# Cross-attention and routed experts: scores from keys folded through Wq, and the short-mask path written as one list of steps

### What does this kernel compute?

```python
q = split(layernorm(x) @ Wq + bq); k = split(ctx @ Wk + bk); v = split(ctx @ Wv + bv)
scores = einsum('bhqd,bhkd->bhqk', q, k) / 8
scores = where(mask, -inf, scores)               # True hides a key
x = x + merge(softmax(scores) @ v) @ Wo + bo
h = layernorm(x)
logits = h @ w_gate + b_gate
e, p = argmax(softmax(logits)), max(softmax(logits))
x = x + p * (relu(h @ W1[e] + b1[e]) @ W2[e] + b2[e])
```

### What does the change do?

The short path no longer projects queries. Wq is transposed and scaled, less its first row, and multiplied by the keys of each head (a fold), so that one 512-column product of the normalised rows with the folded keys gives the scores of 8 heads; the first column of the normalised rows is a constant 1 that carries bq. Keys and values are no longer zero-padded; products read the 64 rows of a head. The order of the short path is one written list of steps, with some drains moved between VectorE (.v) and ScalarE (.s). Masks and flag are computed first, and loads are reordered. The router's weights are centred by their column means, logits come from raw rows of x, scaled by the row's inverse deviation, and the transposes no longer wait for the normalisation. Routing runs over groups of 4, 2 and 2 tiles (before: 2, 2, 2, 1, 1), with ranks counted from all tiles before. Early expert tiles stand in the list, and the expert tiles stand inside each arm of the branch, with the test of the last tiles turned round (`used == i` leaves). The diff is 2,200 lines; its core:

```diff
-    ROUTED = [[QT * b + j for j in range(QT)] for b in range(B - 1)] + [[QT * (B - 1) + j] for j in range(QT)]
+    ROUTED = [[0, 1, 2, 3], [4, 5], [6, 7]]
...
+        SHORT_STEPS = """
+        keys_drain.s 0 | keys_drain.s 3 | keys_drain.s 1 | wq_turn 0 | wq_turn 1 | x_statistics 0 | mask_bias
+        x_power 0 | x_normalise 0 | bias_column | keys_drain.s 2 | wq_drain 0 | fold 0 | x_turn 0 | wq_drain 1
+        fold_drain.s 0 0 | fold 1 | fold_drain.v 0 1 | fold 2 | fold_drain.s 1 1 | fold_drain.s 2 0 | x_drain.v 0
+        fold_drain.v 1 0 | fold_drain.s 2 1 | x_statistics 1 | score 0 | fold 3 | values 0 | max 0 | fold_drain.s 3 0
...
+        max 14 | turn_drain.s 12 | score 15 | choose 1 | max 15 | exp 14 | rank 1 | multiply 13 | rank_drain 1 | turn 13
+        vo 3 | inverse 14 | gates 1 | turn_drain.s 13 | multiply 14 | vo_drain.v 3 1 | vo_drain.s 3 0 | exp 15 | turn 14
+        out 12 | early_slots 0 | turn_drain.v 14 | early_turn 0 | out 13 | early_slots 1 | inverse 15 | early_turn 1
+        early_turn_drain 0 | x1 6 | early_slots 2 | place 1 | late_constants | multiply 15 | early_turn_drain 1
+        early_hidden 0 | early_stage 1 | early_relu 0 | out 14 | turn 15 | turn_drain.v 15 | early_turn 2
+        row_statistics 6 | early_hidden 1 | out 15 | x1 7 | early_result 0 | scatter 1 0 | early_relu 1 | h_T 2
+        row_statistics 7 | h_drain.s 2 | ln2 2 | early_result 1 | logits 2 | h_power 2 | early_stage 2 | early_finish 0
+        early_finish 1 | choose 2 | early_turn_drain 2 | gates 2 | scatter 1 1 | early_hidden 2 | rank 2 | rank_drain 2
+        place 2 | counts | early_relu 2 | early_result 2 | late_table | early_finish 2 | scatter 2 0 | scatter 2 1
+        """
...
+                def turn_queries(i):
...
+                    for c in range(4):
+                        m = 4 * i + c
+                        last = pe.transpose(turn_bank[i][:, c * P:(c + 1) * P], wq_sb[:, m * P:(m + 1) * P], ident[:])
...
+                def fold(i):
...
+                    for c in range(2):
+                        for r in range(2):
+                            rows = slice(r * DH, (r + 1) * DH)
+                            last = pe.matmul(fold_bank[i][r][:, c * KEYS:(c + 1) * KEYS], wq_T[rows, 2 * i + c, :],
+                                             k_T[rows, 2 * i + c, :], start=True, stop=True)
...
+                def outer_values(b):
...
+                                last = pe.matmul(vo_bank[r][c * TAIL:(c + 1) * TAIL, i * D:(i + 1) * D],
+                                                 v_T[rows, 2 * i + c, b * TAIL:(b + 1) * TAIL], wo_sb[rows, 2 * i + c, :],
+                                                 start=True, stop=True)
...
+                    pe.matmul(bank[:].rearrange("p (h w) -> p h w", w=TAIL), ident_bf[:],
+                              mask_bias[:, j, 0:TAIL].unsqueeze(1).to_broadcast([P, BANK // TAIL, TAIL]),
+                              start=True, stop=False, skip_group_check=True)
+                    pe.matmul(bank[:].rearrange("p (r m w) -> p r m w", r=2, w=TAIL), normed_T[:, n * P:(n + 1) * P],
+                              folded[:, :, 4 * g:4 * g + 4, b * TAIL:(b + 1) * TAIL],
+                              start=False, stop=True, skip_group_check=True).then_inc(short["score"], 1)
...
+                dve.scalar_tensor_tensor(out=wg_centred[:], in0=out_bank[:, 0:E], scalar=-1.0 / D, in1=wg_sb[:],
+                                         op0=ALU.mult, op1=ALU.add).then_inc(router_centred, 1)
...
+                    last = dve.scalar_tensor_tensor(out=logits[:, t, :], in0=bank[:, j * E:(j + 1) * E],
+                                                    scalar=token_rows[:, t, RSTD:RSTD + 1], in1=bg_wide[:, 0, :],
+                                                    op0=ALU.mult, op1=ALU.add)
...
+            with pe.If(flag == 1):
+                short_attention()
+                finish()
+            with pe.Else():
+                full_attention()
+                finish_early()
+                finish()
```

More of the change, by code:

```diff
@@ L274, in odd_on_scalar, with semaphores @@
[L274 to L284, removed]
+        short_chain = sem("short_chain")
+        def semaphores(name, signals):
+            return {signal: sem(f"{name}_{signal}") for signal in signals}
+        full = semaphores("full", (
+            "ctx_loaded", "mask_ready", "x_filled", "x_drained", "filled", "drained",
+            "odd_drained", "scored", "max_ready", "exp_done", "inv_ready", "normalised", "turn_filled", "turn_drained",
+            "out_filled", "dve_done"))
@@ new lines, in xattn_moe @@
+        place 2 | counts | early_relu 2 | early_result 2 | late_table | early_finish 2 | scatter 2 0 | scatter 2 1
+        """
+        short_steps = [(step.split()[0], *map(int, step.split()[1:])) for step in SHORT_STEPS.replace("\n", "|").split("|") if step.strip()]
+        SIGNALS = ("keys_drain", "wq_turn", "wq_drain", "bias_column", "x_turn", "x_drain", "fold",
+                   "fold_drain", "values", "values_drain", "vo", "vo_drain", "mask_bias", "score", "max", "exp", "inverse",
+                   "multiply", "turn", "turn_drain", "out", "h_T", "h_drain")
@@ L294, in rotating @@
                     turn += 1
-            keys = [("k", m) for m in range(0, FT, 1 if W == SK else 2)]
-            values = [("v", m) for m in range(0, FT, 1 if W == SK else 2)]
             held = None
             for b in range(B):
[L301 to L308, removed]
+                yield from rotating([("ctx", b)] + [("v", m) for m in range(FT)] + [("vo", b, c) for c in range(2 * GROUPS)]
+                                    + [("k", m) for m in range(FT)] + [("q", b, m) for m in range(0, FT, 2)])
                 for j in range(QT):
-                    for g in range(groups(W)):
+                    for g in range(GROUPS):
                         now = (b, j, g)
                         yield "score", now
-                        if W != SK and b == 0 and j == 1:
-                            yield from rotating([("q", 1, 4)] + values + [("q", 1, 6), ("vo", 0, 0), ("vo", 0, 1)])
-                        spread = W != SK and b == B - 1 and j == 1
                         yield "exp", now, 0
[L319 to L325, removed]
+                        yield "exp", now, 1
                         if g == 0 and j == 0 and b == B - 1:
@@ L352, in steps @@
[L352 to L361, removed]
+                        yield "inverse", now, 1
@@ L362, in steps @@
+                        if g == 0 and j == 1 and b >= 2:
+                            yield "h_T", b - 2
+                        if g == 0 and j == 0 and b == B - 1:
+                            yield "rank", 0
+                        if g == 0 and j == 1 and b == B - 2:
+                            yield "logits", 0
+                        if g == 0 and j == 0 and b == B - 1:
+                            yield "scatter", 0
                         held = now
+                yield "turn", held, 0
@@ L406, in work_until @@
+        def work_until(stage):
             count = 0
-            for kind, at, *_ in steps(W):
+            for kind, at, *_ in full_steps():
                 count += kind == "work"
@@ new lines, in full_attention @@
+            def full_attention():
+                pool.memset(zero_padded[:, 0:FT * SK], 0.0).then_inc(zeros_ready, 1)
+                deviation(0)
+                deviation(1)
+                pool.memset(zero_padded[:, FT * SK + DVE_ZEROS:2 * FT * SK], 0.0).then_inc(zeros_ready, 1)
+                routing_constants()
+                for j in range(QT):
+                    last = pool.tensor_scalar(mask_bias[:, j, :], mask_u8[:, j, :], MASKED, None, ALU.mult)
+                last.then_inc(full["mask_ready"], 1)
+                residual()
+                for kind, at, *rest in full_steps():
+                    if kind == "inverse":
+                        n, r = number(*at), rest[0]
+                        pool.wait_ge(full["inv_ready"], 2 * n + r + 1)
+                        p = probs[:, n % 2, r, :]
+                        inv = inv_sum[:, n % 2, r, 0:1].to_broadcast([P, BANK])
+                        pool.tensor_tensor(p, p, inv, ALU.mult).then_inc(full["normalised"], 1)
@@ L659, in odd_heads @@
-                    last.then_inc(signals["odd_drained"], 1)
-                count = turns = 0
-                for kind, at, *rest in steps(W):
+                    act.activation(kv_full[DH:P, stage[1], 1, :], bank[DH:P, :], ACT.Identity,
+                                   bias=bias_T[DH:P, col:col + 1]).then_inc(full["odd_drained"], 1)
+                count = 0
+                for kind, at, *rest in full_steps():
                     if kind == "work":
                         count += 1
-                        if odd_on_scalar(W, at):
-                            odd_heads(at, rest[0], count)
+                        if at[0] in ("k", "v"):
+                            odd_head(at, rest[0], count)
```

(194 more changed lines are left out.)

1227 lines of the change are left out of this document (684 added, 543 removed).

### What did one profiled run look like?

The page is one execution under the profiler, slowest core; times in us unless marked ns, Lnnn a source line. Parts: engine busy times, 40 slices in busy tenths (PEclk is TensorE's granted clock), DMA queues, the critical chain, the costliest instruction groups (busy, mean ns, idle before and its releaser), DMA issues.

```text
span 147.3 us, 3040 instructions
## 1 busy us (share of the span) xinstructions
PE 118.5 (80%) x851; PEld 106.4 (72%) x851; DVE 98.7 (67%) x321; ACT 70.3 (48%) x353; POOL 58.4 (40%) x84
## 2 busy tenths in 40 slices
PE   5649699979999998998979938888098999899030
PEld 5636488957799997996969928878098899789020
DVE  5379966467756887859698899897172847666110
ACT  0210171978929292943919316347215286575000
POOL 8429690230142423055520347135303615655610
PEclk9965999999999999999999999999959999999975
DMA  4892999999999300000100001101102332200100
GB/s 129 270 362 53 288 234 281 253 208 223 388 302 300 118 0 0 7 0 0 39 0 4 2 0 37 37 21 49 42 7 77 78 88 62 64 24 14 30 1 7
DMA packets 17610, 15.09 MB, mean 102 GB/s; under 512 B 1256, under 2 KB 14756, under 8 KB 17584
## 3 DMA queue, kind: packets, MB, share of 16 engines
q1 hardware_dynamic: 16528, 13.10, 34.9%
q0 software_dynamic: 672, 1.07, 2.3%
q10 hardware_dynamic: 384, 0.62, 1.6%
HBM read 8.92 MB, written 6.19 MB: 103 GB/s over the span
## 4 chain that ended last, share of the span: by engine, by line
PE 43%; DVE 21%; ACT 18%; issue 10%; DMA 3%; POOL 1%; DVEq 1%; ACTq 0%; POOLq 0%
ACT probs L642 15%; PE bank L804 7%; PE bank L816 7%; PE bank L714 4%; PE bank L896 4%; PE bank L925 4%; PE bank L852 4%; DMA x_tok<-in_x 3%; PE bank L721 3%; DVE q_T L1064 3%; DVE neg_max L1234 3%; PE bank L911 2%; DVE vo L1223 2%; PE bank L870 2%; ACT zero_padded L612 2%
## 5 line engine op out<-in xcount | busy, mean ns | idle before, releaser
L642 ACT ACTIVATE probs<-bank,neg_max 128x64 f32<-128x64 f32 x120 | 35.7, 349 | 19.0 <-DVE neg_max L1234 19.0
L538 POOL TENSOR_TENSOR probs<-probs,inv_sum 128x512 f32<-128x512 f32 x15 | 15.6, 1043 | 42.7 <-DVE inv_sum L1260 42.7
L642 ACT ACTIVATION_READ_ACCUMULATOR probs<-bank,neg_max 128x1 f32 x120 | 29.1, 242 | 0.0
L816 PE MATMUL bank<-w_sb,zero_padded 128*128 x104 | 15.1, 291 | 4.8 <-issue 4.4
L612 ACT ACTIVATE zero_padded<-bank,b_stage 128x128 f32<-128x128 f32 x52 | 14.8, 373 | 8.0 <-PE bank L804 7.4
L714 PE MATMUL bank<-normed_T,wq_sb 128*128 128x256 f32 x64 | 18.0, 415 | 0.0
L925 PE MATMUL bank<-vo,probs_T 128*128 128x128 f32 x128 | 15.9, 277 | 2.1 <-DVE probs_T L1240 2.0
L896 PEld LDWEIGHTS bank<-zero_padded,q_T 128*128 128x128 f32 x128 | 16.8, 192 | 0.9
L816 PEld LDWEIGHTS bank<-w_sb,zero_padded 128*128 128x128 f32 x104 | 13.2, 200 | 5.4 <-issue 5.3
L925 PEld LDWEIGHTS bank<-vo,probs_T 128*128 128x128 f32 x128 | 14.9, 192 | 3.0 <-issue 2.8
L896 PE MATMUL bank<-zero_padded,q_T 128*128 128x128 f32 x128 | 16.9, 275 | 0.0
(11 more groups left out here) (162 smaller groups left out, 203.8 us busy)
## 6 DMA issues: line engine op xcount, KB each, us to landing
regions<-empty_row SPq DMA_DIRECT2D x1, 4224.0 KB, 22.7
w_sb<-in_L_ffn_W SPq DMA_DIRECT2D x1, 2048.0 KB, 27.4
vo<-regions SPq DMA_DIRECT2D x15, 66.0 KB, 1.8
wq_sb<-in_L_xattn_Wq ACTq DMA_DIRECT2D x1, 512.0 KB, 4.1
x_tok<-in_x SPq DMA_DIRECT2D x2, 256.0 KB, 4.8
wk_sb<-in_L_xattn_Wk SPq DMA_DIRECT2D x1, 512.0 KB, 6.2
wv_sb<-in_L_xattn_Wv SPq DMA_DIRECT2D x1, 512.0 KB, 7.0
wo_sb<-in_L_xattn_Wo SPq DMA_DIRECT2D x1, 512.0 KB, 8.0
```

The costliest lines, as they stand in the source:

```text
L538: pool.tensor_tensor(p, p, inv, ALU.mult).then_inc(signals["normalised"], 1)
L642: last = act.activation(probs[:, n % 2, r, c], score_bank[n % 2][r][:, c], ACT.Exp, bias=neg_max[:, n % 2, r, i:i + 1], accum_out=row_sum[ ...
L816: last = pe.matmul(banks[2 + i % 2][:, 0:D].unsqueeze(1), hidden[:, i % 2, c * P:(c + 1) * P], w2_sb[:, bass.ds(e, 1), c * D:(c + 1) * D], ...
```

### What were the times without the change?

| | |
|---|---|
| time, median of 3 runs | 150.73 us (149.12 to 151.29) |
| the profiled execution | 149.21 us, span 147.3 us |
| TensorE busy (PE) | 118.5 us, 80% |
| VectorE busy (DVE) | 98.7 us, 67% |
| ScalarE busy (ACT) | 70.3 us, 48% |
| GpSimd busy (POOL) | 58.4 us, 40% |
| chain that ended last | PE 43%, DVE 21%, ACT 18%, issue 10% |

### What was expected?

TensorE was taken to bound the attention. The 147.3 us span less 14 (to the last output), 6 (to the first late tile) and 3 (exit), plus 1 (GpSimd), gives about 125; 2 us above span makes 127 us, range 119 to 138.

### Faster or slower?

Faster: a run takes 16.4% less time than it did.

The changed kernel takes 124.94 us (median of ten runs, 123.46 to 128.01), the kernel before beside it 149.80 us. The ratio is 0.836, with a 95% interval of 0.831 to 0.842. The profiled execution took 124.41 us with a span of 122.7 us, against 149.21 and 147.3.

A forecast was written before the change was run, and what follows sets the result against it.

The forecast's parts named there:

- TensorE bounds the attention: Attention, first score to last output: TensorE sets its 72.4 us; removing nearly all query projections frees 18.0 us of TensorE.
- First score at about 17 us: Start of the kernel: early loads of the keys' weights and the fold bring the first score to about 17 us from 23.7.
- about half of the query projections ahead of the first score: Ahead of the first score: about half of the removed query projections, 18.0 us of TensorE in all, lie there.
- 65 us from there to the last output: Attention: TensorE's 46, about 12 and some 5 us make 63; with bubbles the last output ends near 82, 14 us sooner.
- 14 us from the last output to the first late tile: Behind the attention: early tiles inside it, router without normalised rows, finish in the branch; 14 us instead of 20.3, 6 less.
- 3 us from the turned exit, 1 paid back: Late tiles: TensorE's 3.36 us far-branch exit moves behind its last product, 3 less; GpSimd may pay back 1 at its exit.
- The forecast's way to the other side: Attention: written order makes VectorE stall sixteen half-steps by some 2 us, eating 23 us, giving 154 us; chance of slower 0.04.

### Why was the prediction right in its sum, and where its steps were not?

The forecast was 127 us (119 to 138) and the kernel takes 124.94 us. The main cause of the gain of 24.9 us, with its largest single part, is that the query projections left the attention: from the first score to the last output the time fell by 11.5 us, from 72.4 to 60.9, and with the products and drains of twelve of the sixteen projection steps put back, in the new order, it was 75.3 us. Of the rest, 5.8 us came ahead of the first score and 6.7 behind the last output. The forecast's stages missed to both sides, so that part of the closeness is luck: up to the last output 17.2 us were saved, not 14, from there to the first late tile 6.7, not 6, and behind it 0.6, not 2.

- **TensorE bounds the attention: only half the account.** With the query products alone put back on TensorE, the stretch grew by 8.9 us and the kernel took 135.75 us. But with twelve VectorE operations of the drains' size alone put back, the shortest run took 130.61 us, 5.7 us more than the changed kernel, and the others 135 to 136, although VectorE was busy for only 43.3 of 60.9 us; ten of the twelve stood on the chain that ended last. The prediction named the query drains as removed too, but priced TensorE alone. What shortened the stretch is work taken from two engines that wait for one another at each half-step: scores, maxima, exponentials, inverse sums, products, transposes, drains. With both put back the stretch was 75.3 us, 5.7 us longer than with the products alone. VectorE lost 12.4 us of work there, of which 8.0 were query drains; what the drains that moved to ScalarE are worth, no run shows.
- **First score at about 17 us: it came at 17.9,** against 23.7 before. No run took this stage apart, and in the runs whose edits lie behind it the first score came at 17.3 to 19.5 us. The forecast put about half of the query projections ahead of the first score; in the trace of the kernel before it is 7.0 of 18.0 us of products and 4 of 16 drains. Its sum does not use that share. The eight transposes of Wq and the fold took 1.0 and 4.3 us, as estimated (4 to 7).
- **65 us from there to the last output: it took 60.9.** The mis-sized terms partly cancel. The values and their products with Wo, put at 12 us, about what they took before (3.9 and 8.5 us), now measure 4.0 and 4.4 us. But scores with their masks, turns and outputs measure 48.8 us, not 46, and everything else, routing and early tiles above all, 9.7 us, not 5. So by groups of instructions the sum is 66.9 us, above the 63 of the forecast. The stretch is shorter even so, because the start of one group lies over the end of the one before (a group that starts at 33.68 us takes 1.10, and the next starts at 34.71), which such a sum counts twice: TensorE is busy for 56.5 us in it, and 4.5 us are gaps, not 2. Before, the groups added up to 77.2 us and the engine was busy for 65.7. The products of 64 rows and 64 columns pass faster than whole ones: the next product starts 1.03 us after the first of 32 instructions, where it starts 0.89 us after the first of 8 instructions of 128 x 128. By the Trainium skill, "TensorEngine Tiling (Array Packing)", section Key Properties, different tiles of the array can load weights and multiply in parallel. The trace agrees, at 32 ns an instruction against 111.
- **14 us from the last output to the first late tile: 13.6.** With the early expert tiles moved back behind the routing, this way took 17.8 us and the kernel 128.83 us. So moving them forward is worth 4.2 of the 6.7 us saved on the way, and the attention grew by only 0.6 us for them. But the late tiles, which took 21.9 us with the early ones right ahead of them, took 23.5 us, so that 1.9 us of the 4.2 remain.
- **3 us from the turned exit, 1 paid back: the late tiles with the end gained 0.6, not 2.** The mechanism was right and its price too small: with the old test back on TensorE, VectorE and GpSimd, TensorE stood for 4.03 us ahead of its last product and the kernel took 129.47 us, 4.5 us more. By the Trainium skill, "Runtime: NRT & Kernel Launch", section Instruction fetch mechanics, a taken branch to a target outside the current fetch window waits for the fetch of its page. The trace shows the gap and that it moves with the direction of the test, not what fills it. What the forecast left out is what ate the gain. TensorE idled for 4.4 us ahead of the first late tile, and its granted clock was 0.50 from 91.2 to 96.1 us, the lower level of 1.2 GHz: two groups of products of the first tiles took 2.01 and 1.88 us instead of 1.06. With the gap filled by products of ones, the late tiles took 1.5 us less, though the kernel's time, 123.40 to 126.80 us, shows no gain. Another 0.9 us (23.53 less the 21.14 of before without its gap of 3.81, less that 1.5) went into waits between the last tiles, and 0.8 us more passed between TensorE's last product and the end, where GpSimd scatters one tile about every 2 us.

The forecast's way to the other side, VectorE stalling every half-step in the written order, was no empty fear: VectorE's work does lie on the chain. It did not come about: the change took 12.4 us of VectorE's work out of that stretch, and with twelve drains and their products put back the kernel still took only 137 to 143 us. No run separates the written order from that work. Its figure of 154 us does not come out of its terms either: sixteen stalls of 2 us are 32 us, which on 127 give 159.

### What carries over to other kernels?

An engine that is busy for 70% of a stretch can still lie on its critical path, if it takes turns with another one in a fixed order; price what a change removes on each of them, and add work back to either alone to see. Work of a later stage that is ready early can ride in an earlier stage's gaps (three expert tiles cost 0.6 us there and saved 4.2 us behind it, of which 1.7 were lost again in the late tiles). When a stage is shortened, look at what stands idle ahead of the next: here TensorE's clock was halved for the first tiles behind a 4.4 us wait, which took back 1.5 us.

### What was not expected of the hardware?

In the changed kernel a VectorE operation on 128 x 2 elements takes 2.26 us, where its neighbour of the same size takes 0.16; it starts just after a GpSimd addition of 2.35 us and ends with it. From the timeline:

```profile
37.95 2.35 POOL L497 TENSOR_TENSOR x_bo<-x_tok,bo_wide 128x1024 f32<-128x1024 f32 x1
38.06 2.26 DVE L1292 TENSOR_SCALAR blown<-row_min 128x2 f32<-128x2 f32 x1
40.36 0.16 DVE L1293 TENSOR_TENSOR dead_row<-blown 128x2 f32<-128x2 f32 x1
```

The same pair took 2.35 and 2.28 us with the drains put back, at 42.78 and 42.87 us, and there the wait stands on the chain. In the kernel before the two are apart: the VectorE operation takes 0.17 us at 16.1 us, and the GpSimd addition of 2.36 us starts at 19.8 us. So the operation is slow only beside the addition; that GpSimd holds VectorE up is read from these times, and no run moved the two apart in the changed kernel.
